# Running the last stage of a graph network backwards from what lies in SBUF, with most statistics aggregated ahead

**Profile.** One profiled execution on the slowest core, in us unless ns is written; L12 is line 12 of the kernel. 1 busy time (PEld: TensorE's weight loads), 2 busy tenths in 40 slices (PEclk: granted clock), 3 DMA queues, 4 the chain that ended last, 5 costly groups with the idle time before them and its releaser, 6 DMA issues. The chain is left out here.

```text
span 2243.8 us, 37106 instructions
## 1 busy us (share of the span) xinstructions
PE 1813.5 (81%) x9434; PEld 1389.9 (62%) x9434; DVE 1753.6 (78%) x4085; ACT 1289.0 (57%) x2259; POOL 1488.2 (66%) x1477
## 2 busy tenths in 40 slices
PE   3899978888888787799999988998998994555553
PEld 3677766767767675455555546777777773444443
DVE  4999996777777677588888876767766776888887
ACT  2565656777767676233333324444444445999998
POOL 4777737777777776787777737777777771333333
PEclk9999999999989988899999999999999996555555
DMA  2666665777767675566666637666656656999997
GB/s 83 190 208 205 209 217 184 237 225 218 222 204 214 193 215 175 182 205 205 202 199 207 202 134 237 224 216 210 206 198 204 203 175 231 402 402 399 400 403 307
DMA packets 196037, 513.43 MB, mean 229 GB/s; under 512 B 42430, under 2 KB 67036, under 8 KB 195994
## 3 DMA queue, kind: packets, MB, share of 16 engines
q1 hardware_dynamic: 84326, 232.38, 33.3%
q10 hardware_dynamic: 55220, 193.08, 21.9%
q0 software_dynamic: 56448, 87.51, 13.7%
HBM read 387.04 MB, written 192.50 MB: 258 GB/s over the span
## 5 line engine op out<-in xcount | busy, mean ns | idle before, releaser
L484 POOL DMA_INDIRECT mg<-max_rows,ptr x392 | 434.5, 1108 | 149.4 <-issue 115.8
L484 POOL DMA_INDIRECT ag<-agg_rows,ptr x392 | 394.0, 1005 | 147.9 <-issue 113.9
L841 PE MATMUL p_ps_a<-w_dst,p_xt_sb 128*128 128x256 f32 x1568 | 380.7, 399 | 69.8 <-ACT p_xt_sb L860 69.8
L841 PEld LDWEIGHTS p_ps_a<-w_dst,p_xt_sb 128*128 128x128 f32 x1568 | 305.9, 200 | 119.7 <-ACT p_xt_sb L860 66.9
L1220 PE MATMUL q_ps_h<-q_xt,w_h 128*128 128x512 f32 x1176 | 323.1, 410 | 59.5 <-DVE an L1301 58.7
L518 PE MATMUL ps_y<-ident,th 128*128 128x128 f32 (+1 forms) x784 | 189.6, 422 | 168.4 <-ACT th L1383 144.4
L518 PEld LDWEIGHTS ps_y<-ident,th 128*128 128x128 f32 (+1 forms) x784 | 151.6, 221 | 206.2 <-DVE r_res L1430 159.6
L1220 PEld LDWEIGHTS q_ps_h<-q_xt,w_h 128*128 128x128 f32 x1176 | 208.1, 191 | 107.8 <-issue 72.1
L484 POOL DMA_INDIRECT xs<-in_x,src_cols x196 | 220.4, 1124 | 59.7 <-issue 59.1
L484 POOL DMA_INDIRECT b_xs_sb<-x,src_cols x196 | 197.1, 1006 | 68.1 <-issue 48.5
L898 DVE TENSOR_TENSOR total<-mg,p_ps_a 128x1024 f32<-128x1024 f32 x98 | 119.2, 1216 | 150.7 <-DMA mg<-max_rows,ptr 134.0
(11 more groups left out here) (139 smaller groups left out, 3724.7 us busy)
## 6 DMA issues: line engine op xcount, KB each, us to landing
x_ring<-x SPq DMA_DIRECT2D x194, 512.0 KB, 6.6
p_x<-in_x SPq DMA_DIRECT2D x97, 512.0 KB, 4.5
x<-yo ACTq DMA_DIRECT2D x97, 512.0 KB
out<-r_yo ACTq DMA_DIRECT2D x97, 512.0 KB, 6.6
h_t<-hs ACTq DMA_DIRECT2D x73, 512.0 KB
ht<-h_t SPq DMA_DIRECT2D x73, 512.0 KB, 7.8
max_rows<-rows ACTq DMA_DIRECT2D x49, 512.0 KB, 2.9
agg_rows<-b_rows_sb ACTq DMA_DIRECT2D x49, 512.0 KB, 5.3
```

Source lines behind the costliest of these rows:

```text
L484: nc.gpsimd.indirect_dma_start(out=dest[:, w.slot(4), j, :], out_offset=None, in_=table, in_offset=bass.IndirectOffsetOnAxis(ap=cols[:, w. ...
L841: mm = nc.tensor.matmul(ps_a[0:n, w.slot(2), j, :], xt[:, w.slot(2), c, j * P:j * P + n], w_dst[:, c, :], start=(c == 0), stop=(c == C - 1))
```

**Starting point.**

| what | us |
|---|---|
| median of 3 runs | 2242.7 |
| profiled execution | 2245.81 |
| span of its trace | 2243.8 |
| PE busy | 1813.5 (81%) |
| DVE (VectorE) busy | 1753.6 (78%) |
| ACT (ScalarE) busy | 1289.0 (57%) |
| POOL (GpSimd) busy | 1488.2 (66%) |
| HBM read, written | 387.04 MB, 192.50 MB |

**Reference program.**

```python
agg = jax.ops.segment_sum(msg, dst, num_segments=n_nodes) * norm
h = agg + w_bias + loop_msg              # loop_msg = ccorr(x, loop_rel) @ w_loop
mean = jnp.mean(h, axis=0)               # over all nodes, per channel
var = jnp.var(h, axis=0)
h = (h - mean) * jax.lax.rsqrt(var + BN_EPS) * bn_gamma + bn_beta
out = layernorm(x + jnp.tanh(h))         # layernorm over the 256 channels of a node
```

**Modification.** The last stage takes the tiles in descending order. The last four tiles of h aren't stored to h_t: hs now lives through both stages and still holds three of them, kept_h the fourth. x_ring likewise still holds x1 of the last four, and the early loads of the first four are left out. When 89 of the 98 tiles have their statistics, VectorE aggregates those (mv_early) and writes the result back into h_stats as one entry of three numbers: count, mean, and variance times count. The last aggregation then runs from there over 57 numbers per channel instead of 588. The programs of the last stage on all engines, and VectorE's of the message stage, are written out for every tile (unrolled) instead of looped.

```diff
+        f_early = sem("f_early")
+        hs = sb("hs", [P, 3, C, TILE])
+        EARLY = NT - 9
+        def tile_of(w):
+            return NT - 1 - w.t
+        def slot_of(w):
+            return tile_of(w) % 4
...
                 pipelined(sp, NT, [(0, load_x1)])
-                for t in range(4):
-                    sp.wait_ge(q_xt, (NT - (NT - 1 - t) % 4) * C)
-                    sp.dma_start(x_ring[:, t, :, :], node_rows(x1, t, False)).then_inc(r_x[t], 16)
...
                 def store_h(w):
-                    if is_kept(w):
+                    if is_kept(w) or (w.base is None and w.t >= NT - 4):
                         return
...
-                all_stored(act, q_st, NT, (C - 1) * 16, 3)
+                all_stored(act, q_st, NT - 4, slots=3)
...
-                pipelined(dve, NT, [(0, low_xt), (0, scale_sum), (2, statistics)])
+                def aggregate_early(w):
+                    if w.t != EARLY - 1:
+                        return
+                    count = float(EARLY * TILE)
+                    dve.wait_ge(q_bn, EARLY * C)
+                    for m in range(C):
+                        a = v.bn_aggr(out=mv_early[:, m, :], in_=h_stats[:, m, 0:EARLY * 6])
+                    a.then_inc(f_early, 1)
+                    dve.wait_ge(f_early, 1)
+                    v.memset(h_stats[:, :, EARLY * 6 - 3:EARLY * 6 - 2], count)
+                    v.tensor_copy(out=h_stats[:, :, EARLY * 6 - 2:EARLY * 6 - 1], in_=mv_early[:, :, 0:1])
+                    v.tensor_scalar(out=h_stats[:, :, EARLY * 6 - 1:EARLY * 6], in0=mv_early[:, :, 1:2],
+                                    scalar1=count, scalar2=None, op0=ALU.mult).then_inc(f_early, 1)
+
+                unrolled(NT, [(0, low_xt), (0, scale_sum), (2, statistics), (3, aggregate_early)])
+                dve.wait_ge(f_early, 2)
                 dve.wait_ge(q_bn, NT * C)
                 for m in range(C):
-                    a = v.bn_aggr(out=mv[:, m, :], in_=h_stats[:, m, :])
+                    a = v.bn_aggr(out=mv[:, m, :], in_=h_stats[:, m, EARLY * 6 - 3:])
...
             def _(sp):
                 def load(w):
...
+                    u, s = tile_of(w), slot_of(w)
+                    if w.t < 4:
                         return
...
+                    if s != 3:
+                        sp.wait_ge(r_th, w.t - 3)
+                        sp.dma_start(hs[:, s, :, :].rearrange("p c n -> p (c n)"),
+                                     h_t[u:u + 1, :, :].rearrange("o p n -> (o p) n")).then_inc(r_h[s], 16)
+                    sp.wait_ge(r_sum, (w.t - 3) * 2)
+                    sp.dma_start(x_ring[:, s, :, :], node_rows(x1, u, False)).then_inc(r_x[s], 16)
+
+                unrolled(NT, [(0, load)])
...
                 def squash(w):
...
+                    n = TP if w.t == 0 else P
+                    s = slot_of(w)
+                    source = kept_h[:, tile_of(w) // 4, :, :] if s == 3 else hs[:, s, :, :]
+                    if s != 3:
+                        need(act, r_h[s], w.t // 4 * 16)
...
-                pipelined(act, NT, [(0, squash), (4, normalise), (5, store)])
+                unrolled(NT, [(0, squash), (4, normalise), (5, store)])
...
-                pipelined(pe, NT, [(0, back)])
+                unrolled(NT, [(0, back)])
...
-                pipelined(dve, NT, [(1, add), (3, shift), (2, statistics), (2, variance)])
+                unrolled(NT, [(1, add), (3, shift), (2, statistics), (2, variance)])
...
-                pipelined(pool, NT, [(0, rsqrt)])
+                unrolled(NT, [(0, rsqrt)])
```

More of the change, by code:

```diff
@@ L1172, in gnn_kernel @@
             xt = [sb(f"q_xt{k}", [P, 2, C, TILE], F32R, at=mem) for k in range(2)]
-            hs = sb("hs", [P, 3, C, TILE], at=mem)
             mv = sb("q_mv", [P, C, 2], at=mem)
+            mv_early = sb("mv_early", [P, C, 2], at=mem)
             ps_x = ps("q_ps_x", [P, 2, C, TILE], mem)
@@ L1259, in store_h @@
                     dest = h_t[ds(w.t, 1), :, :].rearrange("o p n -> (o p) n")
[L1260 to L1265, removed]
+                    act.dma_start(dest, source.rearrange("p c n -> p (c n)")).then_inc(q_st[w.slot(4)], 16)
                 pipelined(act, NT, [(0, copy_xt), (1, add_bias), (2, store_h)])
-                all_stored(act, q_st, NT, (C - 1) * 16, 3)
+                all_stored(act, q_st, NT - 4, slots=3)
                 act.wait_ge(f_v, 1)
@@ L1339, in gnn_kernel @@
         with mem, nc.Block() as block:
-            ht = sb("ht", [P, 3, C, TILE], at=mem)
             th = sb("th", [P, 2, C, TILE], at=mem)
@@ L1355, in load @@
                 def load(w):
[L1356 to L1368, removed]
-                        return
-                    need(sp, r_sum, (w.t - 3) * 2)
-                    sp.dma_start(x_ring[0:n, s, :, :], node_rows(x1, w.t, w.last)).then_inc(r_x[s], 16)
-                pipelined(sp, NT, [(0, load)])
+                    u, s = tile_of(w), slot_of(w)
+                    if w.t < 4:
+                        return
+                    if s != 3:
[5 more added lines that the diff above has]
+                unrolled(NT, [(0, load)])
             @block.scalar
@@ L1377, in squash @@
                 def squash(w):
-                    n = TP if w.last else P
-                    if not is_kept(w):
-                        landed(act, r_h, w, extra=16 * (C - 1) if w.last else 0)
+                    n = TP if w.t == 0 else P
[3 more added lines that the diff above has]
+                        need(act, r_h[s], w.t // 4 * 16)
                     need(act, r_bk, w.t - 1)
                     for m in range(C):
-                        a = nc.scalar.activation(part(th[:, w.slot(2), :, :], m, n), part(h_tile(ht, w), m, n),
+                        a = nc.scalar.activation(part(th[:, w.slot(2), :, :], m, n), part(source, m, n),
                                                  ACT.Tanh, bias=bn_shift[:, m:m + 1], scale=bn_scale[:, m:m + 1])
@@ L1397, in store @@
                 def store(w):
-                    n = TP if w.last else P
+                    n = TP if w.t == 0 else P
                     act.wait_ge(r_y, w.t + 1)
-                    act.dma_start(node_rows(out, w.t, w.last), yo[0:n, w.slot(4), :, :]).then_inc(r_st[w.slot(4)], 16)
-                pipelined(act, NT, [(0, squash), (4, normalise), (5, store)])
+                    act.dma_start(node_rows(out, tile_of(w), w.t == 0), yo[0:n, w.slot(4), :, :]).then_inc(r_st[w.slot(4)], 16)
+                unrolled(NT, [(0, squash), (4, normalise), (5, store)])
                 all_stored(act, r_st, NT)
@@ L1423, in add @@
                 def add(w):
-                    n = TP if w.last else P
-                    s = w.slot(4)
+                    n = TP if w.t == 0 else P
+                    s, ring = w.slot(4), slot_of(w)
                     dve.wait_ge(r_bk, w.t + 1)
-                    landed(dve, r_x, w)
+                    need(dve, r_x[ring], w.t // 4 * 16)
                     need(dve, r_y, w.t - 3)
                     for k in range(2):
-                        v.tensor_tensor(out=res[0:n, s, 2 * k:2 * k + 2, :], in0=x_ring[0:n, s, 2 * k:2 * k + 2, :],
+                        v.tensor_tensor(out=res[0:n, s, 2 * k:2 * k + 2, :], in0=x_ring[0:n, ring, 2 * k:2 * k + 2, :],
                                         in1=ps_y[0:n, w.slot(2), 2 * k:2 * k + 2, :], op=ALU.add).then_inc(r_sum, 1)
                 def statistics(w):
-                    n = TP if w.last else P
+                    n = TP if w.t == 0 else P
                     dve.wait_ge(r_sum, (w.t + 1) * 2)
```

**Forecast.** A chain of waits was taken to bound the border, transfers and ScalarE the stage behind it; 9.5 us (border) + 1.5 (loads of h) - 2.5 (tail, early aggregation, programs) = 8.5 us, from 2242.7 to 2234.2 us, range 2227 to 2241.

**After the run.** New time over old: 0.9934, so faster.

The changed kernel takes 2230.2 us (median of 10 runs, 2225.34 to 2237.52) against 2244.2 us for the kernel before in the same comparison; the ratio is 0.9934 with a 95% interval of 0.9919 to 0.9949, so 11 to 18 us less. The profiled execution took 2225.34 us, with a span of 2223.5 us; it is the fastest of the ten.

What follows compares the result with a forecast made beforehand.

Steps and rivals of the forecast that it cites:

- The border: Between the two last stages, a chain of waits from last gather to first tanh: 9.5 us gained in all.
- The aggregation: At the border, the two last aggregations over 57 instead of 588 numbers: 0.7 instead of 5.48 us, 4.8 us gained.
- The first tanh: At the border, its 2.21 us wait for a transfer goes, its tile being in SBUF; 1.28 us of table load stay.
- The early loads of x1 and stores of h: At the border, VectorE waits 5.00 us for the last gather beside them; those loads and some stores go, 2.5 us gained.
- The sum: Whole kernel: 9.5 + 1.5 - 2.5 = 8.5 us gained, from 2242.7 to 2234.2 us.
- The early aggregation: 5 us of VectorE some six tiles before the message stage's end, of which 0.5 us was charged as loss.
- The first step: Behind the border, transfers (DMA 1.02 busy at 402 GB/s) and ScalarE (busy 48.39 of 50 us) share the limit.
- The longer programs: Written-out programs: a second amount like the 0.47 MB of instructions fetched before, charged 1 us.
- The rival: Engines stand still for instruction fetches: two 7.8 us waits eat the gain, four give about 2257 us; slower, chance 0.08.
- The three loads of h that go: Last stage: three of 73 loads, about 1.4 MB, 3.5 us of transfer, go; counted as 1.5 us gained.
- A start with nothing loading ahead: Start of the last stage: a reason, with ScalarE close behind, to count 1.5 of 3.5 us for the dropped h loads.
- the full last tile: End of the last stage: the last tile is now a full one, charged 1 us more in the tail.

**Why the time came out in the range, and where its steps failed.**

The forecast was 2234.2 us with a range of 2227 to 2241; the kernel took 2230.2. The direction and the main cause held: most of the gain is at the border between the two last stages, where 11.9 of the 16.2 us lie that the trace shows from the issue of the last gather to the issue of the last store (from that gather to the first tanh 25.1 us before, 13.2 after). In three more traces of kernels with the old border it took 22.2 to 24.1 us, so the gain there is 9 to 12 us. It comes from a last aggregation over 57 instead of 588 numbers (4.8 us), a last gather without loads beside it and a projection at a higher clock behind it (4.9 us), and a first tile that already lies in SBUF (2.2 us). The other 4.3 us lie in the last stage, from the first tanh to the issue of the last store (360.0 us before, 355.6 after), and come from the programs that are written out, which alone gain 6.9 us there.

The size was not right. A gain of 8.5 us was forecast, and the timed runs show 14.0 (11 to 18). The time lies in the range because the range is wide, and because the forecast started from 2242.7 us, the median of three runs, where ten runs gave 2244.2. That much is luck.

- **The border was put at 9.5 us and gave 11.9.** The aggregation was sized at 4.8 us and gave 4.8 (0.68 instead of 5.48 us), and with it alone taken back out of the change the border grew by 4.6 us. The first tanh was to gain 2.21 us from finding its tile in SBUF, and gained 2.2. The early loads of x1 and stores of h were put at 2.5 us; with the four loads alone moved away, VectorE scaled the last tile 3.1 instead of 7.4 us after the last gather's issue, and with the stores gone too 2.4. In the change this step gained 2.8 us.
- **The sum left out TensorE's clock at the border, 2.1 us more.** TensorE had stood idle for 4.26 us ahead of the last projection and its granted clock from 1860 to 1865 us was 0.70 of 2.4 GHz, so partly at the lower level of 1.2 GHz; six of its matmuls took 2.02 us in either half of the projection and take 1.18 after the change, where TensorE goes from one tile to the next. With only the loads moved, 1.86 us of idleness left them at 1.18; with the old border and 2.83 us of idleness in another trace they took 2.02 again. In two more it had idled one tile earlier (2.62 and 3.07 us), and there the matmuls of that tile were the slow ones: six of 512 columns in 2.90 and 2.64 us, against 1.64 us for such a group at the full clock. The Trainium skill, "TensorE: Matmul & The Clock Gate", section "Loop structure matters more than you think", names a long wait for a DMA between matmuls as what sends TensorE cold. These traces agree with it: the slow groups stand behind the waits for the gather.
- **The early aggregation was charged 0.5 us for its delay; it cost about 0.1 us.** The last projection starts 5.8 us after the last gather's issue with it and 5.7 without. Its bubble lies some five tiles ahead (TensorE idle for 3.84 us up to 1834 us) and is made up by the end: behind it TensorE shows no idle stretch up to the last projection.
- **The first step, that transfers and ScalarE share the limit of the last stage, failed for the kernel before.** DMA engines 1.02 busy at 402 GB/s looked like a limit, but when VectorE's and GpSimd's programs alone were written out, the same transfers ran at 419 GB/s. The stage was held by a ring between these two engines: shift, row statistics and aggregation on VectorE, addition and root on GpSimd, 3.60 us per tile. With the other three programs alone written out it stayed at 3.60 us. Once the ring runs at 3.44 us, the transfers do become the limit, from some 40 to 64 tiles on.
- **The longer programs were charged 1 us; they paid.** The same six programs, alone written out in the old kernel, shortened the last stage from 360.0 to 353.1 us, at 3.43 to 3.49 us per tile over its first two thirds, and made the kernel faster by 0.22% (0.07 to 0.37%). Fetching 0.78 instead of 0.47 MB of instructions held up nothing that the trace shows: from 1880 to 2215 us of the change only 0.8 us of the engines' idle time is put down to nothing that the profile shows.
- **The rival, engines that stand still for instructions, didn't come true, and its prices don't add up.** Two waits of 7.8 us are 15.6 us, more than the 8.5 us of gain that they were to eat, and four on top of 2234.2 us give about 2265 us, not 2257.
- **The three loads of h that go were credited with 1.5 us, and no gain from them is seen.** The last stage of the change took 355.6 us, that with all loads and the same programs 353.1 us. A start with nothing loading ahead cost nothing either: GpSimd's first instruction came 8.2 us after the first tanh (8.6 before). Nor did the full last tile, charged 1 us: from GpSimd's start on it to the last store it took 3.7 us both times.

So the sum was 2.4 us too low at the border. For the last stage it counted a loss of 0.5 us (1.5 for the loads against 1 for the tail and 1 for the programs) where 4.3 us were gained: it had the wrong sign for the programs (6.9 us gained by them alone), a gain for the loads that isn't there, and a charge for the tail that wasn't due.

What stays open is why the transfers slow down in the later part of the last stage. In all kernels with VectorE's and GpSimd's programs written out, loads of h land later and later (in the change after 9.5 us between 1900 and 1950 us, after 12.9 between 2100 and 2150; before after 7.6 to 8.6 throughout), the pace goes from 3.44 to 3.6 us per tile and more, and the engines move 394 to 396 GB/s, less than the 402 of the slower loops. From 2033 to 2207 us of the change, 74.2% of the chain of work that ended last is the landing of these loads, so there they set the pace. It happens in ascending and in descending order, so the order is not the cause; what is was not tried.

**What to carry to other kernels.**

Ask of a stage with a full-looking DMA what one tile's pace is and follow it round: if the pace is the same in every group of tiles and the engines' instructions follow each other with small gaps in a ring, the gaps set it, and a busy share near 1 is no proof of a limit. Then look again once the ring is shorter: here the transfers took over after some 40 to 64 of 98 tiles. At a border that everything must pass, look at what else is in flight just then: loads made early for the next stage can delay the one transfer that all wait for. And take waits away together: the early aggregation alone ran into the stores (3.0 us) that the rest of the change removes.

**What the runs showed that was not expected.**

A loop cost 0.16 us per tile in this ring, and not once per round of four: 0.09 us at every tile between VectorE's shift and its row statistics, 0.08 us at two of four tiles between VectorE's aggregation and GpSimd, and the rest in smaller gaps. The Trainium skill, "Advanced Engine Details and Errata", section "Control Flow Timing", prices a branch at about 51 to 108 ns. Once per round of four tiles that would be at most 0.03 us per tile for one engine and 0.05 us for both, worked out from that page as an estimate. The trace shows some three times as much, so the branch alone is not what the loop costs here. What in the looped form does was not tried.

DMA engines that are 1.01 to 1.03 busy moved anything from 394 to 419 GB/s of the same 512 KB transfers.
